# Bank-by-bank order of accumulation in all six segments of a graph attention head

### What does this kernel compute?

```python
h = jnp.einsum('ni,hif->hnf', x, W)                  # x 6144x512, W 8x512x64
s1 = jnp.einsum('hnf,hf->hn', h, a1)
s2 = jnp.einsum('hnf,hf->hn', h, a2)
scores = jax.nn.leaky_relu(s1[:, :, None] + s2[:, None, :], negative_slope=0.2)
scores = jnp.where(adj[None] > 0, scores, -9e15)     # adj 6144x6144 int32
att = jax.nn.softmax(scores, axis=-1)
out = jnp.einsum('hnm,hmf->hnf', att, h)
out = jax.nn.elu(jnp.transpose(out, (1, 0, 2)).reshape(N, 512))
return layernorm(x + out)
```

### Which lines change?

All six segments of a pass now go bank by bank: for each of the six banks, all 8 column tiles, and for each of these the up to three accumulators of the bank. Before, the segments 1 to 4 went through the positive masks first, column tile by column tile and in it through the 8 row tiles, and then through the negative masks likewise. The `else` branch (lines 996 to 1003) stays in the file and is no longer taken. The wait for the negative masks (`neg_done`) stands before bank 2, which holds the positive accumulators 6 and 7 and the negative accumulator 8.

```diff
@@ -979,7 +979,7 @@
                                          V[hp][:, s * SEG + c, sg], start=first, stop=(s == NSEG - 1 and c == SEG - 1),
                                          skip_group_check=True)
 
-                    if s in (0, NSEG - 1):
+                    if s >= 0:
                         for bank in range(6):
                             if bank == 2:
                                 pe.wait_ge(neg_done, q + 1)
```

### What did one profiled run look like?

The page is one execution under the profiler, slowest core; times in us unless marked ns, Lnnn a source line. Parts: engine busy times, 40 slices in busy tenths (PEclk is TensorE's granted clock), DMA queues, the critical chain, the costliest instruction groups (busy, mean ns, idle before and its releaser), DMA issues.

```text
span 2861.3 us, 88675 instructions
## 1 busy us (share of the span) xinstructions
PE 2556.5 (89%) x40139; PEld 2434.9 (85%) x40139; DVE 2321.7 (81%) x2220; ACT 2168.1 (76%) x2590; POOL 3.2 (0%) x18
## 2 busy tenths in 40 slices
PE   6987759999998999989999889899988999899996
PEld 6933339899998998989989889899988999899996
DVE  5454458888889888889988898988898888888886
ACT  1145568878788788888878878888888878888784
POOL 0000000000000000000000000000000000000000
PEclk9589989999999999999999999999999999999998
DMA  6557775453565544656344645444655445331210
GB/s 184 162 128 175 190 187 192 141 184 129 189 209 191 174 145 165 210 185 221 128 165 153 221 170 199 165 160 157 239 186 179 147 165 197 115 131 60 100 55 31
DMA packets 286451, 463.96 MB, mean 162 GB/s; under 512 B 15056, under 2 KB 212048, under 8 KB 267600
## 3 DMA queue, kind: packets, MB, share of 16 engines
q1 hardware_dynamic: 286032, 457.55, 48.7%
HBM read 387.71 MB, written 69.80 MB: 160 GB/s over the span
## 4 chain that ended last, share of the span: by engine, by line
PE 65%; ACT 17%; DVE 8%; issue 6%; DMA 4%; SPq 0%; DVEq 0%; ACTq 0%
PE ps L978 59%; ACT shared L440 13%; DMA v_scratch<-z 4%; PE ps L919 2%; ACT z L471 2%; PE ps L894 2%; PE ps L908 1%; DVE z L710 1%; DVE shared L678 1%; DVE stats L747 1%; ACT z L500 1%; DVE adj_f L579 1%; DVE shared L686 1%; ACT z L474 1%; ACT z L467 1%
## 5 line engine op out<-in xcount | busy, mean ns | idle before, releaser
L978 PE MATMUL ps<-shared 128*128 128x130 f16 x36864 | 2210.9, 224 | 200.8 <-DVE z L710 179.1
L978 PEld LDWEIGHTS ps<-shared 128*128 128x128 fp8e4 x36864 | 2185.1, 100 | 208.1 <-issue 208.1
L440 ACT ACTIVATE shared<-s1b,n 128x1024 int8<-128x1024 f32 x864 | 915.8, 1137 | 44.5 <-PE ps L978 39.6
L440 ACT ACTIVATE shared<-z,n 128x1024 int8<-128x1024 f32 x864 | 915.6, 1137 | 38.9 <-PE ps L978 38.9
L678 DVE TENSOR_TENSOR shared<-shared,adjt 128x2048 int32<-128x2048 int32 x288 | 659.4, 2289 | 246.9 <-ACT shared L440 246.9
L686 DVE TENSOR_TENSOR shared<-shared,adjt 128x2048 int32<-128x2048 int32 x288 | 658.1, 2285 | 0.0
L436 ACT CAST z<-ps 128x512 int32<-128x512 f32 x120 | 70.2, 585 | 314.1 <-PE ps L894 314.1
L666 DVE TENSOR_SCALAR shared<-s1b,sc 128x1024 int8<-128x1024 f32 x288 | 203.2, 748 | 37.7 <-PE ps L978 37.7
L666 DVE TENSOR_SCALAR shared<-z,sc 128x1024 int8<-128x1024 f32 x288 | 203.1, 748 | 23.5 <-PE ps L978 23.3
L945 PE MATMUL ps<-shared 128*128 128x512 f32 x384 | 189.7, 653 | 6.0 <-ACT z L471 6.0
L579 DVE TENSOR_SCALAR adj_f<-adj_in 128x2048 uint8<-128x2048 int32 x144 | 175.8, 1221 | 22.0 <-PE ps L894 22.0
(11 more groups left out here) (74 smaller groups left out, 612.8 us busy)
## 6 DMA issues: line engine op xcount, KB each, us to landing
shared<-v_scratch SPq DMA_DIRECT2D x144, 1040.0 KB, 8.5
adj_in<-in_adj_dram SPq DMA_DIRECT2D x144, 1024.0 KB, 6.9
adjt_scratch<-z SPq DMA_DIRECT2D x120, 256.0 KB, 6.7
adjt<-adjt_scratch SPq DMA_DIRECT2D x30, 1024.0 KB, 8.6
v_scratch<-z SPq DMA_DIRECT2D x48, 520.0 KB, 5.7
z<-in_x_dram SPq DMA_DIRECT2D x48, 256.0 KB, 3.2
s1b<-negs_scratch SPq DMA_DIRECT2D x24, 512.0 KB, 6.4
z<-negs_scratch SPq DMA_DIRECT2D x24, 512.0 KB, 8.1
```

What stands on the lines that cost most here:

```text
L440: return act.activation(cmp_i8[s % 3][:, c * IB:(c + 1) * IB], s1b[n % 2], ACT.Sign, bias=n2[:, h, s * SEG + c:s * SEG + c + 1])
L978: return pe.matmul(ps[:, r // PER_BANK, at:at + REG], m[:, c * IB + t * P:c * IB + (t + 1) * P], V[hp][:, s * SEG + c, sg], start=first, s ...
```

### How fast was the old version?

| | us |
|---|---|
| median of 3 runs | 2858.42 |
| lowest and highest | 2855.95, 2863.99 |
| time of the profiled execution | 2863.03 |
| its span in the profile | 2861.3 |

### What was predicted before the run?

The prediction took TensorE to bound the attention heads. Pace (under 2.5 us) and the first head's mask wait (up to 0.9 us) summed to between 0 and +3 us, giving 2859 us, range 2853 to 2866 us.

### Did it help?

Change in run time: +0.41%.

| | before | changed |
|---|---|---|
| median of 20 executions, us | 2856.93 | 2871.51 |
| lowest and highest, us | 2843.03, 2869.55 | 2855.25, 2881.48 |
| ratio to before, 95% interval | | 1.0041 [1.0022, 1.0060] |
| span of the profiled execution, us | 2861.3 | 2871.4 |
| its mean granted clock | 0.929 | 0.926 |

The changed kernel is slower by 0.41%, and lies outside the forecast range. A later comparison on another chip (the last experiment) gave 1.0006 [0.9986, 1.0026]. Single executions of either kernel spread over 26 us, so the size of the change has to be read from the trace.

The account below looks back on a forecast made before the run.

Parts of the forecast that it names:

- TensorE bounds the heads: In the attention heads: TensorE is the bound, line 978 alone busy for 2210.9 of 2861.3 us.
- the new order adds no waiting between two passes: Between segments 5 and 0: the wait, 3.26 us in one head, lies where the change leaves the order untouched.
- both orders keep the same pace: Middle segments: 56.6 ns a step in both orders, difference under 0.1 ns, so under 2.5 us over 24576 matmuls.
- the earlier wait for the negative masks: Middle segments: the wait comes 0.9 us earlier, after 48 matmuls, not 64; masks are ready except in the first head.
- the 0.9 us forecast: First head only, where a pair is late: the earlier mask wait may add up to 0.9 us, once.
- segment 0 can be left out of the sum: Start of each head: some microseconds at a lower clock, in a segment whose order of matmuls the change does not touch.
- The strongest way to slower: Middle segments: bank order costs half a nanosecond more per matmul, 12 us in all, so 2871 us; slower given 5%.

Follow-up runs that it names:

- the last experiment: The changed kernel as it is against the kernel before, on another chip, with the granted clock of every execution: ratio 1.0006 [0.9986, 1.0026].

### Why the prediction missed

**That TensorE bounds the heads, and that the new order adds no waiting between two passes: right.** TensorE's wait for the readout of the accumulators before a pass was 179.1 us in all before and 176.1 us after. (A pass is one head of one block, in six segments of 128 matmuls; the idle time between two passes is called a seam here.)

**That both orders keep the same pace, within 0.1 ns a matmul: wrong, and this is the main cause of the slowdown that is shown.** Two middle segments went from 14.674 to 14.735 us, 0.24 ns a matmul. Over the 96 pairs this makes 5.8 us, 0.20% of the kernel, where the prediction had under 2.5 us, and the same change timed once more, with the clock of every execution on record, showed 5.5 us (1.7 to 9.3) more of time x clock. (The time of an execution is split by its mean granted clock: time x clock is nearly the work and waits at full speed, and time x (1 - clock) what the low clock took away.) The prediction had compared one segment in the bank order (weight loads of 7.29 us) with a pair in the tile order (14.52 us) and taken off the last load's 0.10 us from both. A segment that follows the transposes begins, in the weight loads, with a step of 25 ns in place of 56 to 57 ns; this edge is 0.2 ns a step when spread over 127 steps and 0.1 ns over 255, and together with the rounding it hid the difference. The matmul rows of the same stretch would have given it: with the shortest matmul's 0.22 us taken off, (7.45 - 0.22) / 127 = 56.93 ns in bank order and (14.67 - 0.22) / 255 = 56.67 ns in tile order, 0.26 ns x 24576 = 6.4 us. The Trainium skill, "TensorE: Matmul & The Clock Gate", section "Wait — 56ns, not 53.3ns?", gives a step at full clock of N / 2.4 GHz plus about 2.5 ns, an estimate of 56.7 ns for 130 columns; the pair of 14.67 us (56.67 ns a step) agrees, and what lies above it is what was to be explained.

**What makes the bank order slower is not the use of one bank after another, but the two signs in bank 2.** Of about 31 ns a segment, 22.7 ns arise in bank 2, the one bank that holds positive and negative accumulators, so that neighbouring matmuls change between the two halves of the values, 260 bytes apart. With bank 2 summed in two passes, one for each sign, the pair took 14.69 us. With the masks made to alternate at every matmul and the values kept, it took 14.67 us, so neither the weights' buffer nor the changing of PSUM banks costs anything; with the values alternating it took 14.93 us. Several matmuls in a row into one bank, or one accumulator eight times in a row (bank 5, +2.3 ns), are nearly free. The other 8 ns or so of the 31 arise in the banks 3 to 5; what makes them was not tried.

**That the earlier wait for the negative masks meets nothing but in the first pass: right.** No middle segment of a later pass grew beyond its 14.73 or 14.74 us. In the first pass the pair went from 16.30 to 17.54 us, and to 16.98 us in the second profiled execution of the changed kernel; the 0.9 us forecast is not separated there from the clock, since with the old order and two more matmuls segment 1 of that pass alone took 9.42 us where 7.4 us is usual.

**That segment 0 can be left out of the sum: wrong, and this is why the range was too narrow.** The pace alone would not have left the range: 2858.4 + 5.8 = 2864.2 us lies below its upper end of 2866 us. The sum put the low clock at the seams down as unchanged. Segment 0 took between 7.45 and 10.3 us in the kernel before, by how much of it ran at 1.2 GHz after the idle time of the seam. How much that is depends on where the seam falls against the moments at which the clock changes its level: behind waits of 3.2 to 3.3 us, segment 0 took 10.12 to 10.25 us in one range of places and 7.45 us in another, alike in eight of nine traces. The length of a pass moves the next seam. With eight more matmuls in each pass and no other order, 21.7 us more work, the ratio to before was 0.9918 [0.9890, 0.9945], with a mean granted clock of 0.944 in place of 0.924; the same theory had forecast a gain there, of about half that size. Time x (1 - clock) fell by 57 us (50 to 64), time x clock rose by 31 us (27 to 36). The same page of the Trainium skill, section "What's actually happening", says that the clock's decisions run freely and are not reset when a kernel starts; the spread of 26 us between executions of one kernel fits that. The changed kernel's seams and segments 0 took 624.4 us in one profiled execution and 610.4 us in another, and 618.6 us in that of before. So a median of 3 executions (2855.95 to 2863.99 us) was no measure of the spread: 20 executions of the same kernel went from 2843.03 to 2869.55 us.

**The strongest way to slower named the right step and nearly the right time, 2871 us, but with a size that was not there.** It had put 0.5 ns a matmul and 12 us on the pace; the pace was half of that, so that the time agreed is luck. The other half of the 12 us of the first comparison cannot be divided up for all its executions; in the two profiled ones segment 0 took 8.8 us more in all, and the clock was 0.926 in place of 0.929. That part is not established as a cost of the change. In the second comparison, on another chip, segment 0 took 4.6 us less in all in the profiled execution than in that of before, the low-clock time went the other way (-4.4 us, -11.8 to +2.7) and the ratio was 1.0006 [0.9986, 1.0026]. What is shown is a cost in pace of about 6 us; whether a pass that is 0.12 us longer loses or gains clock on average stays open.

### What carries over to other kernels?

A pace must be compared between stretches of the same length and the same edges: here one step that was 31 ns short at the start of a stretch of 127 was as large as the effect. When matmuls that share a stationary or moving buffer are reordered, count how often neighbours change between the two halves of the moving operand, not how often they change the bank, and keep those of one half together. Going on to the next tile of one half was nearly free even at every matmul (bank 5). A kernel that falls to the low clock at a regular seam can change by 0.8% from a change of 0.45 us in its period, and against the sign of the work added, so before a small change is judged, compare time x clock and time x (1 - clock) over many executions, and try the period itself as a knob.

### What was not expected of the hardware?

- TensorE's steps at 130 columns are 55.8 to 56.8 ns, with a late one of 59 to 60 ns at every second new tile of values where a tile serves three or eight matmuls in a row, and at every fourth step where it serves one (bank 5); it is repaid by up to three quick steps behind it. Where the values change between every two matmuls, the steps alternate between 59.3 and 55.7 ns, 57.5 ns on average, and the debt is not repaid. Why only some new tiles are late, and whether it is the 260 bytes or the change of half that costs, was not tried.
- Changing the weights' buffer and the PSUM bank at every matmul costs nothing measurable (14.67 us for 256 matmuls either way).
- Adding 384 matmuls made a kernel bound by TensorE faster by 0.8%, since the granted clock rose from 0.924 to 0.944.
- One and the same wait of 3.2 to 3.3 us was followed by 128 matmuls in 7.45 us or in up to 10.3 us, by its place between the evenly spaced moments at which the clock changes its level.
